# Layer norm statistics on ScalarE, first states copied by ScalarE, wider row tiles for two TensorE steps, and a new order of steps

**Profile.** One profiled execution on the slowest core, in us unless ns is written; L12 is line 12 of the kernel. 1 busy time (PEld: TensorE's weight loads), 2 busy tenths in 40 slices (PEclk: granted clock), 3 DMA queues, 4 the chain that ended last, 5 costly groups with the idle time before them and its releaser, 6 DMA issues. The chain is left out here.

```text
span 2328.3 us, 43023 instructions
## 1 busy us (share of the span) xinstructions
PE 2167.8 (93%) x14688; PEld 1495.4 (64%) x14688; DVE 2054.9 (88%) x5247; ACT 1098.5 (47%) x3765; POOL 613.9 (26%) x858
## 2 busy tenths in 40 slices
PE   3696999999999999999999999999999999999866
PEld 2474766767676676767667676766767676666533
DVE  1369999999999999999999999999999999999972
ACT  1635273644627364463727346372735536372211
POOL 1122314141232414123241412323141323313200
PEclk8898999999999999999999999999999999999877
DMA  7101001010010101001010100101010000100000
GB/s 264 41 1 42 9 11 49 11 49 1 11 49 11 49 11 49 2 11 49 11 49 11 49 1 18 42 11 49 11 49 1 29 31 11 50 2 29 1 19 9
DMA packets 48984, 69.89 MB, mean 30 GB/s; under 512 B 20512, under 2 KB 26656, under 8 KB 48768
## 3 DMA queue, kind: packets, MB, share of 16 engines
q1 hardware_dynamic: 48768, 67.15, 8.9%
HBM read 50.36 MB, written 16.78 MB: 29 GB/s over the span
## 5 line engine op out<-in xcount | busy, mean ns | idle before, releaser
L1203 DVE TENSOR_TENSOR_SCAN st<-ws,st 128x256 f32<-128x256 f32 x1024 | 646.0, 693 | 0.9 <-POOL st L1061 0.4
L859 ACT ACTIVATE probs_or_mixes<-probs_or_mixes,least 128x128 f32<-128x128 f32 x1024 | 398.7, 404 | 149.1 <-DVE least L1150 148.4
L1192 DVE TENSOR_TENSOR st<-bank_pair,kT 128x1016 f32<-128x1016 f32 x256 | 308.8, 1206 | 30.5 <-PE bank_pair L712 28.7
L1061 POOL COPY st<-s 128x8 f32<-128x8 f32 x256 | 64.0, 266 | 1015.8 <-PE bank L735 523.0
L1213 DVE TENSOR_TENSOR st<-st,rT 128x1024 f32<-128x1024 f32 x256 | 320.0, 1255 | 0.6
L1150 DVE CUSTOM_DVE_ANT_0 probs_or_mixes<-bank,nmask 128x128 f32<-128x128 f32 x1024 | 226.9, 284 | 76.9 <-POOL nmask L1049 38.2
L1085 POOL TENSOR_TENSOR probs_or_mixes<-probs_or_mixes 128x512 f32<-128x512 f32 x160 | 199.1, 1275 | 76.2 <-DVE probs_or_mixes L1263 76.2
L859 ACT ACTIVATION_READ_ACCUMULATOR probs_or_mixes<-probs_or_mixes,least 128x1 f32 x1024 | 207.4, 203 | 0.0
L1091 POOL TENSOR_TENSOR rstd<-rstd,mhalf 128x1 f32<-128x1 f32 x96 | 80.1, 834 | 442.9 <-DVE rstd L1234 442.9
L712 PE MATMUL bank_pair<-v_hi,sel 32*128 32x256 f32 x1024 | 183.2, 340 | 13.6 <-DVE st L1192 13.6
L565 PE MATMUL bank<-kbd,inputs_turned 32*128 32x256 f32 x1024 | 148.6, 400 | 29.9 <-DVE least L1150 25.8
(11 more groups left out here) (146 smaller groups left out, 4178.9 us busy)
## 6 DMA issues: line engine op xcount, KB each, us to landing
inputs_turned<-in_ctx_turned SPq DMA_DIRECT2D x16, 512.0 KB, 3.6
inputs_turned<-in_x_turned SPq DMA_DIRECT2D x16, 512.0 KB, 4.7
xin<-in_x SPq DMA_DIRECT2D x16, 512.0 KB, 3.8
x<-xin SPq DMA_DIRECT2D x16, 512.0 KB, 4.0
keep<-x SPq DMA_DIRECT2D x16, 512.0 KB, 3.5
out<-keep SPq DMA_DIRECT2D x32, 256.0 KB, 2.0
wo<-in_wo SPq DMA_DIRECT2D x2, 1024.0 KB, 11.5
nmask<-in_mask SPq DMA_DIRECT2D x16, 128.0 KB, 3.9
```

The costliest lines, as they stand in the source:

```text
L859: last = fn(pr[:, n % 4, j, :], pr[:, n % 4, j, :], ACT.Exp, bias=least[:, n, j:j + 1], scale=-1.0, accum_out=rsum[:, n, j:j + 1])
L1192: tt(dst, src, over(kv, DU, 1), ALU.mult).then_inc(outer.sem, 1)
L1203: last = nc.vector.tensor_tensor_scan(v, ws[:, c].rearrange("p b t -> p (b t)"), v, 0.0, ALU.mult, ALU.add)
```

**Timings so far.**

| what | value |
|---|---|
| median of 3 runs (lowest to highest) | 2332.5 us (2331.7 to 2333.0) |
| the profiled execution's own time, its span | 2330.42 us, 2328.3 us |
| PE busy | 2167.8 us, 93% |
| DVE busy | 2054.9 us, 88% |
| ACT busy | 1098.5 us, 47% |
| POOL busy | 613.9 us, 26% |

**Reference program.**

```python
x = attn_out @ Wo + bo + x
x = layernorm(x, eps=1e-6) * gamma + beta              # norm0 and affine0
xn = layernorm(x, eps=1e-5) * ln1_w + ln1_b            # norm1
sx = shifted(xn) - xn
xxx = tanh((xn + sx * maa_x) @ maa_w1)                 # five parts of 32 columns
x5 = xn + sx * (maa_stack + xxx @ maa_w2)              # five mixes
w = exp(-exp(time_decay + tanh(x5[1] @ decay_w1) @ decay_w2))
r, k, v = x5[3] @ Wr.T, x5[0] @ Wk.T, x5[2] @ Wv.T
g = silu(x5[4] @ Wg.T)                                 # x5[4] is the fifth mix of the kernel
s = w * s + k (outer) v; out = r . (u * k (outer) v + s)   # per head of 16, 128 tokens; s starts from ctx
att = groupnorm(out) * gn_w + gn_b                     # over the 16 values of a head
x = x + (att * g) @ Wo.T
xn2 = layernorm(x, eps=1e-5) * ln2_w + ln2_b           # norm2
x = x + sigmoid(xr @ Wr2.T) * (relu(xk @ Wk2.T)**2 @ Wv2.T)
```

**Modification.** The mean and the sum of squares of the three layer norms are formed by two ScalarE passes with accumulation (Copy with scale -1/512, then Square with the mean as bias), and GpSimd gets one small step more to divide by 512 and add epsilon; the bn_stats group leaves VectorE. The 16 copies of first states a group move from GpSimd to ScalarE. The variance of the group norm is laid out as 128 columns by 16 rows of a 32-row tile instead of 64 columns by 32 rows, so the Newton steps on VectorE are 128 wide, and the spreading of the root uses 8 matmuls of 64 rows in place of 16 of 32 rows. The fifth mix multiplies 64 rows (32 of them zero) and stands beside the decay's 64 rows in `decay`, instead of in a step of its own with 32 rows. All four lists are new (those of TensorE and ScalarE are shown); the division of units over PSUM follows from them.

```diff
-TQ = T // 4
+TQ = T // 2
...
 
 
 PE_ORDER = """
-low_rank.0+1 reduce.5+2 key.0 spread.13+2 tdecay.0+1 low_rank.2+1 spread.14+2 proj_r.0+1 spread.15+2 decay.0+1
-proj_v.0+1 proj_k.0+1 spread.0+1 decay.1+1 reduce.6+2 low_rank.4+1 reduce.7+2 spread.1+1 query.0 var.0+2 spread.2+1
-score.0 proj_r.1+1 query.1 spread.3+1 rstd.0+2 proj_g.0+1 proj_g.1+1 score.2 value.0 reduce.0+1 spread.4+1 turn_p.0
-turn_p.1 turn_p.2 score.4 spread.5+1 out.0+2 turn_p.3 score.6 values.0 reduce.1+1 turn_p.4 turn_p.5 out.1+2
-spread.6+1 score.8 proj_v.1+1 flip.0 turn_p.6 proj_k.1+1 turn_p.7 turn_m.0+2 score.10 spread.7+1 values.1 turn_p.8
-turn_p.9 score.12 spread.8+1 share.0 turn_p.10 reduce.2+1 score.14 turn_p.11 project.0 turn_m.1+2 values.2 turn_p.12
-turn_p.13 spread.9+1 reduce.3+1 flip.1 turn_p.14 turn_p.15 spread.10+1 share.1 values.3 ffn_k.0+2 project.1 ffn_k.1+2
-spread.11+1 ffn_r.0+2 ffn_r.1+2 turn_n.0 turn_n.1 ffn_v.0+2 ffn_v.1+2 low.0 reduce.4+1 spread.12+1
+reduce.4+2 spread.12+2 low_rank.0+1 spread.13+2 key.0 reduce.5+2 tdecay.0+1 spread.14+2 low_rank.2+1 proj_r.0+1
+spread.15+2 decay.0+1 proj_v.0+1 proj_k.0+1 spread.0+1 reduce.6+2 decay.1+1 value.0 spread.1+1 reduce.7+2 query.0
+spread.2+1 var.0+2 proj_r.1+1 score.0 rstd.0+2 query.1 score.2 spread.3+1 proj_g.0+1 proj_g.1+1 turn_p.0 turn_p.1
+turn_p.2 reduce.0+1 spread.4+1 score.4 out.0+2 turn_p.3 score.6 spread.5+1 turn_p.4 out.1+2 values.0 reduce.1+1
+turn_p.5 score.8 spread.6+1 proj_v.1+1 turn_p.6 flip.0 proj_k.1+1 turn_p.7 turn_m.0+2 score.10 share.0 spread.7+1
+values.1 turn_p.8 score.12 turn_p.9 turn_p.10 reduce.2+1 turn_p.11 score.14 spread.8+1 project.0 turn_m.1+2 values.2
+turn_p.12 turn_p.13 spread.9+1 turn_p.14 reduce.3+1 flip.1 turn_p.15 spread.10+1 share.1 values.3 project.1 ffn_k.0+2
+ffn_r.0+2 ffn_k.1+2 spread.11+1 ffn_r.1+2 turn_n.0 turn_n.1 ffn_v.0+2 ffn_v.1+2 low.0
 """
 
 ACT_ORDER = """
-low.0+1 key.0 tdecay.0+1 decay.0+1 proj_v.0+1 proj_r.0+1 proj_k.0+1 decay.1+1 square.1+2 query.0 score.0 proj_r.1+1
-score.1 query.1 proj_g.0+1 state.1+1 proj_g.1+1 state.2+1 state.3+1 score.2 turn_p.0 turn_p.1 turn_p.2 score.3
-score.4 turn_p.3 score.5 score.6 turn_p.4 row2.0+2 turn_p.5 score.7 score.8 proj_v.1+1 turn_p.6 apply2.0+2 flip.0
-score.9 apply2.1+2 row0.0 proj_k.1+1 turn_p.7 turn_m.0+2 score.10 turn_p.8 turn_p.9 score.11 share.0 turn_p.10
-score.12 score.13 score.14 turn_p.11 score.15 turn_m.1+2 turn_p.12 turn_p.13 flip.1 turn_p.14 turn_p.15 share.1
-apply0.0 ffn_k.0+2 apply0.1 state.0 ffn_k.1+2 ffn_r.0+2 row1.0 apply1.0 keep_row.0 apply1.1 turn_n.0 turn_n.1
-square.0+1 ffn_r.1+2
+state.0+1 state.1+1 key.0 first.14+2 tdecay.0+1 proj_v.0+1 decay.0+1 first.15+2 proj_r.0+1 first.0+1 proj_k.0+1
+decay.1+1 first.1+1 square.1+2 query.0 first.2+1 proj_r.1+1 state.2+1 score.0 score.1 state.3+1 query.1 score.2
+proj_g.0+1 proj_g.1+1 turn_p.0 first.3+1 score.3 turn_p.1 row2.0+2 turn_p.2 first.4+1 score.4 turn_p.3 norm2.0+2
+score.5 score.6 first.5+1 turn_p.4 score.7 norm2.1+2 first.6+1 turn_p.5 row0.0 apply2.0+2 score.8 apply2.1+2
+first.7+1 flip.0 proj_v.1+1 score.9 turn_p.6 proj_k.1+1 turn_p.7 turn_m.0+2 share.0 score.10 turn_p.8 score.11
+turn_p.9 score.12 turn_p.10 score.13 score.14 turn_p.11 score.15 turn_m.1+2 turn_p.12 turn_p.13 flip.1 turn_p.14
+turn_p.15 share.1 first.8+1 norm0.0 apply0.0 first.9+1 norm0.1 first.10+1 norm1.0 apply0.1 first.11+1 ffn_k.0+2
+norm1.1 apply1.0 ffn_k.1+2 apply1.1 ffn_r.0+2 square.0+1 turn_n.0 turn_n.1 ffn_r.1+2 row1.0 low.0 first.12+1
+keep_row.0 first.13+1
 """
...
             keys = [("mix", 2 * m + p) for p in range(2) for m in range(n, min(n + 2, len(MIX)))]
         elif name == "score":
             keys = [(name, n), (name, n + 1)]
+        elif name == "decay":
+            keys = [("decay", n)] + [("mix", 8 + m) for m in range(2 * n)]
         elif name == "rstd":
             keys = [("rstd", 0), ("rstd", 1)]
         elif name == "reduce":
...
                     pe.wait_ge(sel_ready, 1)
                 ps, full = x_bank(("share", b), g, through("flip", b))
                 for c in range(NC):
-                    last = mm(ps[:, c * P:(c + 1) * P], sel[96:128, c, :].bitcast(F32), low_b[96:128, b * L:(b + 1) * L],
+                    last = mm(ps[:, c * P:(c + 1) * P], sel[96:128, c, :].bitcast(F32), flipped[96:128, :],
                               start=True, stop=True)
                 last.then_inc(full, 1)
 
...
 
                 if k == 0:
                     pe.wait_ge(tanhed.sem, tanhed.after(g, 1))
-                if k == 4:
-                    hold(pe, emptied, g, through("tdecay", 0), (("mix", 8), 0, 0))
-                both = [k, k + 1] if k < 4 else [k]
+                both = [k, k + 1]
                 for p in range(2):
-                    ps = {}
-                    for m in both:
-                        ps[m] = x_bank(("mix", 2 * m + p), g)
+                    ps = {m: x_bank(("mix", 2 * m + p), g) for m in both}
                     for q in range(2):
                         c = 2 * p + q
                         for m in both:
-                            f = MIX[m]
-                            if f < 4:
-                                wt, mv = w2s[32 * f:32 * f + 32, c * P:(c + 1) * P], th[32 * f:32 * f + 32, :]
-                            else:
-                                wt, mv = low2[64:96, c * P:(c + 1) * P], low_b[64:96, :]
-                            last = mm(ps[m][0][:, q * T:(q + 1) * T], wt, mv, start=True, stop=True)
+                            r = slice(32 * MIX[m], 32 * MIX[m] + 32)
+                            last = mm(ps[m][0][:, q * T:(q + 1) * T], w2s[r, c * P:(c + 1) * P], th[r, :],
+                                      start=True, stop=True)
                             if q == 1:
                                 last.then_inc(ps[m][1], 1)
 
...
                 last.then_inc(full, 1)
 
             def decay(g, p):
-                ps, full = x_bank(("decay", p), g, through("tdecay", 0))
+                keys = [("decay", p)] + [("mix", 8 + m) for m in range(2 * p)]
+                banks = [x_bank(key, g, through("tdecay", 0)) for key in keys]
+
+                def low_mm(m, q):
+                    ps, full = banks[m]
+                    r = slice(0, DEC) if m == 0 else slice(DEC, P)
+                    c = 2 * (p if m == 0 else m - 1) + q
+                    last = mm(ps[:, q * T:(q + 1) * T], low2[r, c * P:(c + 1) * P], low_b[r, :], start=True, stop=True)
+                    if q == 1:
+                        last.then_inc(full, 1)
+
                 for q in range(2):
-                    c = 2 * p + q
-                    last = mm(ps[:, q * T:(q + 1) * T], low2[0:DEC, c * P:(c + 1) * P], low_b[0:DEC, :],
-                              start=True, stop=True)
-                last.then_inc(full, 1)
+                    for m in range(p + 1):
+                        low_mm(m, q)
+                if p == 1:
+                    for q in range(2):
+                        low_mm(2, q)
 
             def proj(name, k, wt):
 
...
 
                 pe.wait_ge(squared.sem, squared.after(g, 2))
                 ps, full = y_bank(("var", 0), g)
-                for q in range(4):
+                for q in range(T // TQ):
                     o = 24 - 8 * q
                     for c in range(NC):
                         last = mm(ps[32 * c:32 * c + 32, 0:TQ], mbase[:, o:o + 32], sq[:, c, q * TQ:(q + 1) * TQ],
-                                  start=q == 0, stop=q == 3)
+                                  start=q == 0, stop=q == T // TQ - 1)
                 last.then_inc(full, 1)
 
             def spread_rstd(g, _):
...
                 pe.wait_ge(newton.sem, newton.after(g, 11))
                 ps = [y_bank(("rstd", p), g) for p in range(2)]
                 for m in range(2):
-                    if m == 1:
-                        pe.wait_ge(half_rstd.sem, half_rstd.after(g, 2))
-                    for q in range(4):
-                        for c in (m, m + 2):
+                    for q in range(2):
+                        for p in range(2):
                             o = m * T + q * TQ
-                            last = mm(ps[c // 2][0][:, o:o + TQ], bsel[32 * c:32 * c + 32, q, :],
-                                      y[32 * c:32 * c + 32, :], start=True, stop=True)
-                            if q == 3:
-                                last.then_inc(half_rstd.sem if m == 0 else ps[c // 2][1], 1)
+                            r = slice(64 * p, 64 * p + 64)
+                            last = mm(ps[p][0][:, o:o + TQ], bsel[r, m, q, :], y[r, :], start=True, stop=True)
+                            if m == 1 and q == 1:
+                                last.then_inc(ps[p][1], 1)
 
             def out_(g, b):
                 pe.wait_ge(gated.sem, gated.after(g, 2))
...
                 fn(pT[:, n % 4], ps[:].rearrange("p (j t) -> p j t", j=4), ACT.Copy).then_inc(free, 1)
 
             def flip(g, b):
```

(109 more changed lines are left out.)

**Outcome.** The kernel now needs 1.3% less time.

The kernel after the change takes 2302.44 us (2301.0 to 2304.15, 4 runs) against 2332.46 us (2331.7 to 2333.0, 4 runs): ratio 0.9872, 95% interval 0.9855 to 0.9889. The forecast was 2292 us with a range of 2272 to 2316.

The account below looks back on a forecast made before the run. TensorE was taken as the bound, busy 132.8 of 135 us. Two cheaper steps (26 to 34 us), the layer norm wait (10 us) and fill and drain (3 us) gave 2292 us, 2272 to 2316 in 8 of 10 cases.

Parts of the forecast that it names:

- TensorE's two cheaper steps: Fifth mix and root's spreading on TensorE: together 1.6 to 2.1 us less a period, 26 to 34 us over 16 groups.
- The fifth mix beside the decay: In `decay` on TensorE: two of the mix's four matmuls run beside the decay and hide, about 1.0 us less a period.
- The root's spreading: On TensorE: 2.2 us a period becomes 1.1 to 1.6 us with two tiles at once, 0.6 to 1.1 us less.
- VectorE gives slack, not time: VectorE, second at 128.7 us, loses about 7 us a period; no time gained except 3 us in fill and drain.
- The wait for the layer norm: TensorE's transposes wait 33.8 us in all, 2 us a period; one more feed-forward step ahead gains a third, 10 us.
- the 3 us for fill and drain: Time counted as gained from VectorE's relief in the kernel's fill and drain only: 3 us.
- The rival that was named (2345 us): ScalarE's in-order queue puts statistics and first states behind evacuations; transposes and scans 3 to 4 us late each period; slower: 0.08.

**Why the prediction was right, and where it was not.**

**The main cause is TensorE's two cheaper steps, as forecast.** With the root's spreading as 16 matmuls of 32 rows and the fifth mix in a step of its own again, and everything else of the change kept, the kernel took 2333.8 us, against 2331.8 before the change and 2302.4 after it. The forecast counted 26 to 34 us for the two; together they are 31.3. That the sum fits is partly luck. A plain period (one without a dip of the clock) gets 1.31 us shorter by the two, below the 1.6 to 2.1 that were forecast, and 16 times that is 21 us. By the profiled spans the rest is 8.5 us in five dips of the clock, which the forecast had no term for, and 5.3 at the start and the end. The gain also needs the rest of the change: the same two steps in the kernel before brought 10 us.

**The fifth mix beside the decay: right.** It was priced at 1.0 us a period. Decay half and mix together went from 2.98 to 1.93 us of TensorE's timeline, a plain period from 133.88 to 132.83 us, and the kernel from 2333.8 to 2313.9 us. The profile with both steps back has five periods in which the granted clock dipped, 1.7 us extra each; the two profiles with the root alone back have one and three. This is part of why the kernel gained 20 us and not 16 times 1.05. The Trainium skill, "TensorE: Matmul & The Clock Gate", in "Part 3: Packing small matmuls — row/col tiling", says that several matmuls run concurrently in the array when each is put on a tile of its own; the trace agrees, 12 records of the fused step in 1.93 us where 4 + 8 took 1.06 + 1.92.

**The root's spreading: the term was mis-sized.** I divided the rows' busy time by their count and forecast 0.6 to 1.1 us a period. The row did shrink by 1.08 us, but a plain period only by 0.26. With the root back alone the kernel took 2313.9 us, 11.5 more than after. Of these the middle periods are 3.4 (13 times 0.26), the fill and the drain 4.0, and the rest, about 4, goes with the granted clock: the four executions took 2309.9 us at a mean clock of 0.967 up to 2316.2 at 0.962. The old 32-row matmuls overlapped the scores ahead of them, and of what the shorter step left 0.27 us went into a wait for VectorE.

**"VectorE gives slack, not time": true by itself, but the saving on TensorE was taken as whole in any list.** VectorE was at 128.3 of 134.9 us, and I read 95% as second and harmless. The moves off VectorE with the new lists but without the two TensorE steps gained nothing (2333.8 us, ratio 1.0005, interval 0.9995 to 1.0015): a plain period 0.7 us shorter, but a start 10.5 us later against an end 5.7 sooner, and five dips of the clock for one. What the forecast lacked is that the parts depend on each other. The two TensorE steps in the kernel before took 1.4 us of TensorE's work from a period but only 0.8 us from its length, and brought 10 us (2321.1). In the new lists 1.3 of 1.5 us came through.

Whether the room on VectorE or the lists let it through isn't shown. For the room: the kernel after with 7 us of useless work a period on VectorE took 2357.8 us, 55 more, its plain period 2.5 us longer. But 1.7 of the 2.5 us are waits of TensorE for work that stands behind the useless work in VectorE's list. For the lists: in the old ones, with 6.6 us less on VectorE, TensorE's new wait for the outer product stayed at 0.5 us a period.

**The wait for the layer norm: half right.** I counted 10 us for a third of it. In the middle it went away wholly, 1 us a period, but the new list put a wait of 0.9 us a period in its stead, of the attention's output projection for VectorE's gather. So little of the 10 us came. Nor did the 3 us for fill and drain, where a later start (8.6 us) and an earlier end (9.0 us) cancelled. These two terms are why the time is 2302 and not 2292.

**The rival that was named (2345 us) did not come.** ScalarE's statistics in line with the evacuations did not delay the norms in the new lists. In the old lists with the statistics placed by hand on ScalarE they did: the transposes waited 2.4 us a period for the norm, and the kernel took 2360.1 us. So the danger was real, and the places in the new lists kept it off.

**What to carry to other kernels.**

When two engines run fixed lists in lockstep and the second is nearly as busy (95% here), don't count a saving on the first as whole: here 0.8 of 1.4 us came through in one set of lists and 1.3 of 1.5 in another. Idle work added to the second engine is a test of its room only where nothing that the first waits for stands behind it. Compare the length of single periods as well as the total, for start, end and dips of the clock can hide or imitate a change of the period. Don't take a step's busy time for its share of the clock if it may overlap its neighbours on other row tiles: read from the start of one step to the start of the next in the timeline. To get these two 64-row products side by side it was enough to have them in the same step; their order in it made no difference.

**What was not expected of the hardware.**

Matmuls on separate row tiles overlap even when the program has them one after the other. With two matmuls of the decay, then two of the fifth mix, their eight records started in pairs 13 ns apart, and the step took 1.93 us, as in the alternating order. The Trainium skill, "TensorE: Matmul & The Clock Gate", "Part 2: What happens when you issue a matmul", says that matmuls stay in program order and only weight loads are pulled ahead. These starts differ from that for tiles on separate rows, and the measurement decides. Whether the engine or the building of the program changed the order, the trace doesn't tell.

Full clock is not a given in a run that looks full. In the kernel with both TensorE steps back, the second of these three stretches has half the clock (1.2 instead of 2.4 GHz) almost throughout, while TensorE was fully busy in it and 6.90 of 7 us in the one before:

```profile
690.00:697.00 7.00, 6.90 (x58) 5.84 (x59) 4.75 (x22) 2.63 (x13) 0.00 (x0) 1.00 0.01 2
697.00:700.70 3.70, 3.70 (x11) 2.96 (x10) 3.70 (x13) 3.06 (x18) 0.00 (x0) 0.54 0.00 0
700.70:704.00 3.30, 3.30 (x25) 2.57 (x25) 1.78 (x10) 0.84 (x2) 0.00 (x0) 1.00 0.02 5
```

Each such dip costs 1.7 us (133.9 to 135.6). In the profiles, between 270 and 2130 us, there was none in the kernel after the change, one in the kernel before, two in it with the two TensorE steps alone, one and three in the two runs with the root back, five with both steps back, nine with the load on VectorE ten with the statistics on ScalarE in the old lists, and two in most periods with the statistics back on VectorE.

Most stand at the same few places. In the three kernels with the root back in the new lists, all nine dips begin within 0.6 us of the end of the root's 32 narrow records. In the old lists with the statistics on ScalarE, nine of ten begin within 1.5 us of the end of the 2.4 us wait for the layer norm, and with the load five of nine begin within 0.5 us of the end of the 1.8 to 2.0 us wait for the gather. The same records and waits also pass without a dip in other periods of the same runs, so what sets it off stays open.
